# A graph kernel on one core: which blocks are kept in the first sweep, how the gate bias is added, and how the last cell is split

**Trace summary.** How to read it: one execution, slowest core, us unless ns; L and a number is a source line. 1 busy time by engine, 2 the same in 40 slices (tenths; PEclk the granted TensorE clock), 3 DMA queues, 4 the chain that set the end, 5 groups by cost and what they waited for, 6 DMA issues and landing times.

```text
span 2680.0 us, 24125 instructions
## 1 busy us (share of the span) xinstructions
PE 2370.3 (88%) x8714; PEld 983.9 (37%) x8714; DVE 1038.3 (39%) x1231; ACT 1600.4 (60%) x1312; POOL 95.1 (4%) x188
## 2 busy tenths in 40 slices
PE   1446776889999999999999999999999998999995
PEld 0111222223444444444444433444444343444332
DVE  6899999999311111331001132220120234423323
ACT  5777777787566753766676323344344565656762
POOL 3000000000000000000000130000000110000000
PEclk9957877899999999999999999999999999999997
DMA  9999999999988888988888697666656775668871
GB/s 356 421 422 421 421 421 420 421 421 400 418 306 301 300 302 314 422 323 334 340 331 329 232 415 289 226 216 240 231 214 241 261 303 218 264 237 322 338 308 41
DMA packets 126574, 853.55 MB, mean 318 GB/s; under 512 B 22272, under 2 KB 22432, under 8 KB 23024
## 3 DMA queue, kind: packets, MB, share of 16 engines
q1 hardware_dynamic: 125344, 851.53, 81.8%
q0 software_dynamic: 1104, 0.41, 0.1%
HBM read 849.78 MB, written 2.10 MB: 318 GB/s over the span
## 4 chain that ended last, share of the span: by engine, by line
PE 65%; DVE 25%; DMA 3%; ACT 3%; issue 3%; SPq 1%; DVEq 1%; ACTq 0%; POOL 0%
PE odd L543 21%; PE even L543 20%; DVE ring L1005 19%; PE even L535 6%; PE tail L580 6%; DMA ring<-in_adj_t 3%; PE mid L535 2%; PE mid L774 2%; DVE v L1005 2%; PE tail L535 2%; ACT signs L840 1%; PE odd L580 1%; DVE stat L1005 1%; PE mid L573 1%; PE mid L776 1%
## 5 line engine op out<-in xcount | busy, mean ns | idle before, releaser
L840 ACT ACTIVATE signs<-ring 128x2048 f16<-128x2048 f32 x512 | 958.6, 1904 | 388.3 <-PE tail L580 198.2
L1005 DVE TENSOR_TENSOR ring<-ring 128x2048 f32<-128x2048 f32 x248 | 568.4, 2292 | 50.6 <-DMA ring<-in_adj_t 29.8
L543 PE MATMUL odd<-ring,X 128*128 128x512 f32 x1344 | 581.8, 592 | 0.0
L543 PE MATMUL even<-ring,X 128*128 128x512 f32 x1280 | 557.0, 595 | 2.5 <-DVE X L1005 2.5
L535 PE MATMUL even<-ring,X 128*64 128x512 f32 x2304 | 551.3, 620 | 3.0 <-DMA ring<-in_adj_t 1.5
L846 ACT ACTIVATE signs<-ring 128x2048 f16<-128x2048 f32 x256 | 488.7, 1909 | 18.8 <-issue 0.4
L543 PEld LDWEIGHTS odd<-ring,X 128*128 128x128 f32 x1344 | 254.6, 190 | 315.2 <-issue 313.2
L543 PEld LDWEIGHTS even<-ring,X 128*128 128x128 f32 x1280 | 243.3, 191 | 305.0 <-issue 303.4
L561 PE MATMUL odd<-signs,ones_h 128*32 128x512 f16 x1024 | 121.3, 486 | 196.7 <-ACT signs L840 196.6
L535 PEld LDWEIGHTS even<-ring,X 128*64 128x64 f32 x2304 | 156.4, 141 | 297.3 <-issue 291.1
L1005 DVE TENSOR_TENSOR U<-odd,PT 64x512 f32<-64x512 f32 x10 | 6.9, 686 | 528.9 <-PE odd L543 528.9
(11 more groups left out here) (171 smaller groups left out, 1266.6 us busy)
## 6 DMA issues: line engine op xcount, KB each, us to landing
ring<-in_adj_t SPq DMA_DIRECT2D x808, 1024.0 KB, 7.7
X<-in_x SPq DMA_DIRECT2D x1, 2048.0 KB, 22.7
out_y<-X SPq DMA_DIRECT2D x8, 256.0 KB, 7.6
w_edge<-in_wihe POOLq DMA_DIRECT2D x1, 96.0 KB, 8.3
w_rest<-in_wihn POOLq DMA_DIRECT2D x1, 48.0 KB, 9.2
v<-in_bihe POOLq DMA_DIRECT2D x3, 0.8 KB, 9.5
v<-in_bihn POOLq DMA_DIRECT2D x3, 0.8 KB, 9.2
v<-in_bhhe POOLq DMA_DIRECT2D x3, 0.5 KB, 9.0
```

The costliest lines, as they stand in the source:

```text
L543: last = nc.tensor.matmul(into[:, h * HALF:h * HALF + HALF], X[:, k_tile + kk, :], src[:, kk, h * HALF:h * HALF + HALF], start=first and k ...
L840: nc.scalar.activation(signs[:, (SIGN_NO[t] - 1) % SIGN_SLOTS, :, :], ring[:, SLOT[t], :, :], ACT.Sign)\
L1005: return do(*operands)
```

**Timings so far.**

- time, median of 3 runs: 2687.56 us (2682.36 to 2687.72)
- profiled execution: its own time, its span: 2681.76 us, 2680.0 us
- TensorE (PE) busy: 2370.3 us, 88%
- ScalarE (ACT) busy: 1600.4 us, 60%
- VectorE (DVE) busy: 1038.3 us, 39%
- loads of the matrix: 808 of 1 MB, 318 GB/s over the span
- last 60 us of the span: TensorE busy 28.1 us, DMA share 0.02

**Reference program.**

```python
def _L0_gnn_ref(g_data, g_adj, W):
    a = g_adj + jnp.eye(n)
    deg = a.sum(axis=1)
    dinv = jnp.where(deg > 0, deg ** (-0.5), 0.0)
    return (dinv[:, None] * a * dinv[None, :]) @ g_data @ W
def _L1_gnn_ref(t, x, A):
    outer = 0.01 * jnp.sum(x * (A @ x), axis=1, keepdims=True)
    return 1.0 - 0.1 * x - outer
def _L2_gnn_ref(x, adj, W_weight, W_bias):
    h_k = jax.nn.relu((adj with 1 added on the diagonal) @ x @ W_weight.T + W_bias)
    return h_k / (jnp.linalg.norm(h_k, axis=1, keepdims=True) + EPS)
def _L3_gnn_ref(h, node_adj, edge_adj, ...):      # both are adj; A = adj without its diagonal
    node_support = concatenate([(A > 0) @ h, (A < 0) @ h])
    edge_output = gru_cell(node_support, h, w_ih_e, w_hh_e, b_ih_e, b_hh_e)
    edge_support = gat(h, A, A, W_gat, a_gat)      # softmax over positive, negative and zero entries, then (att * A) @ (h @ W)
    node_output = gru_cell(edge_support, h, w_ih_n, w_hh_n, b_ih_n, b_hh_n)
    return d_edge[:, None] * edge_output + d_node[:, None] * node_output
x = _layernorm(x + _L0(x, adj)); x = _layernorm(x + _L1(x, adj)); x = _layernorm(x + _L2(x, adj)); x = _layernorm(x + _L3(x, adj))
```

**Patch.**

- Sweep 1 visits the upper blocks from right to left and keeps the block just right of the diagonal too, beside the diagonal block, until the degrees of its column are known; the product for layer 0 is then made in sweep 1. Sweep 2 no longer visits these blocks as pairs; rows 4 and 5 are done alone in it, and layer 1 of these blocks is done alone in sweeps 2 and 3. The matrix is loaded in 812 tiles where there were 808. The ring has 18 slots, of which four are later taken by other buffers.
- The gates: the bias is no longer multiplied in on TensorE but added by VectorE while it reads the bank; the columns that both inputs share are arranged so that 192 + 448 columns are multiplied where there were 512 + 256 (and 512 of the bias). One tanh for a whole cell follows on ScalarE.
- The last row's cell is done in two halves.
- In sweep 4 the sign sums are kept within the chain, between asking for the square root and using it.
- The features x are loaded row by row, and most weights later, during sweep 1. A test for negative entries stands after the first row of sweep 5.

```diff
 NEG_INF = -9000000000000000.0
 SLOPE = 0.2
-SLOTS = 14
+SLOTS = 18
 ACC_SLOT = 13
+LATE_SLOT = 14
+PT_SLOT = 16
 SIGN_SLOTS = 4
+LEFT_BANKS = 3
...
+CELLS = [(p, 0, SB // P) for p in range(ROWS - 1)] + [(ROWS - 1, 0, G // 2), (ROWS - 1, G // 2, G)]
+
+
+CELL_AT = [5, 8, 11, 14, 17, 22, 29]
+
...
     for r in range(ROWS):
-        for c in range(r + 1, ROWS):
+        for c in range(ROWS - 1, r + 1, -1):
             visit(1, r, c, "scan1")
         for c in range(r):
             visit(1, r, c, "scan1")
-        visit(1, r, r, "keep", 0)
-
-    visit(2, 4, 5, "alone", 0)
-    visit(2, 6, 7, "alone", 0)
-    for r in range(5, -1, -1):
-        for c in range(ROWS - 1, r, -1):
-            if (r, c) != (4, 5):
-                visit(2, r, c, "pair")
-
-    visit(3, 4, 5, "alone", 1)
-    visit(3, 6, 7, "alone", 1)
-    visit(3, 0, 0, "alone", 1)
-    visit(3, 1, 1, "alone", 1)
-    visit(3, 2, 2, "alone", 1)
+        for c in range(min(r + 1, ROWS - 1), r - 1, -1):
+            visit(1, r, c, "keep", 0)
+
+    def alone(sweep, layer, *blocks):
+        for r, c in blocks:
+            visit(sweep, r, c, "alone", layer)
+
+    alone(2, 0, *FIRST_ALONE)
+    for r in range(3, -1, -1):
+        for c in range(ROWS - 1, r + 1, -1):
+            visit(2, r, c, "pair")
+        if r == 2:
+            alone(2, 1, (6, 7))
+        if r == 1:
+            alone(2, 1, (5, 6), (5, 7))
+
+    alone(3, 1, (4, 7), (4, 6), (0, 0), (0, 1), (1, 2), (1, 1), (2, 3), (2, 2))
     for r in range(1, ROWS):
-        if r >= 3:
-            visit(3, r, r, "alone", 1)
+        if r == 4:
+            alone(3, 1, (4, 5))
+        if r >= 4:
+            alone(3, 1, (r, r))
         for c in range(r):
             visit(3, r, c, "pair")
-
-    for r in (6, 5, 7, 4, 3, 2):
-        visit(4, r, r, "alone", 2)
+        if r == 1:
+            alone(3, 1, (3, 4), (3, 3))
+
+    alone(4, 2, *((r, r) for r in (6, 5, 7, 4, 3, 2)))
     visit(4, 6, 7, "pair")
     visit(4, 5, 7, "pair")
-    visit(4, 1, 1, "alone", 2)
+    alone(4, 2, (1, 1))
     visit(4, 5, 6, "pair")
-    visit(4, 0, 0, "alone", 2)
+    alone(4, 2, (0, 0))
     for r in range(4, -1, -1):
         for c in range(ROWS - 1, r, -1):
...
+def kept_tiles(col):
+
+    rows = [r for r in (col - 1, col) if r >= 0]
+    if col == ROWS - 1:
+        rows.reverse()
+    return [(visit_at(1, r, col) * Q + q, r) for r in rows for q in range(Q)]
...
-            for vis in VISITS[:FIRST_OF[5]]:
+            for vis in VISITS[:EXTRA_AFTER + 1]:
                 load(vis)
-                if vis.n == 0:
-                    sp.dma_start(X[:, :, D:2 * D], x_in.rearrange("p (t c) -> p t c", t=TILES)).then_inc(x_loaded, 16)
-                    sp.dma_start(diag[:, :], diag_in).then_inc(x_loaded, 16)
+                if vis.sweep == 1 and vis.n % ROWS == 1:
+                    r = vis.row
+                    sp.dma_start(X[:, tiles(r), D:2 * D], x_in.rearrange("p (t c) -> p t c", t=TILES)[:, tiles(r), :])\
+                        .then_inc(x_loaded[r], 16)
...
+            def put_late(dst, src):
+                pool.dma_start(dst, src).then_inc(late_loaded, 16)
+
+            put_late(b2_sb, b2.partition_broadcast(P))
+            for n, (bih, bhh) in enumerate(((bihe, bhhe), (bihn, bhhn))):
+                at = n * 4 * D
+                put_late(bias[:, at:at + D], bih[2 * D:3 * D].partition_broadcast(P))
+                put_late(bias[:, at + D:at + 3 * D], bih[0:2 * D].partition_broadcast(P))
+                put_late(bias_state[:, n, D:4 * D], bhh.partition_broadcast(P))
+            put_late(w_edge[:, 0:D], wihe[:, 2 * D:3 * D])
+            put_late(w_edge[:, D:3 * D], wihe[:, 0:2 * D])
+            put_late(w_rest[D:P, 0:3 * D], whhe)
+            put_late(w_rest[0:D, 3 * D:4 * D], wihn[:, 2 * D:3 * D])
+            put_late(w_rest[0:D, 4 * D:6 * D], wihn[:, 0:2 * D])
+            put_late(w_rest[D:P, 4 * D:7 * D], whhn)
...
+            def kept_product(t, r, col):
+
+                into = left_sums[r % LEFT_BANKS]
+                arrived(t)
+                product_alone(ring[:, SLOT[t], :, :], 0, col * G + t % Q * KK, into, t == visit_at(1, 0, 0) * Q)\
+                    .then_inc(pe_used, 1)
+                if t == last_tile(visit_at(1, col, col)) and col < ROWS - 1:
+                    add_own(r, into)
...
                         t = vis.n * Q + q
                         if vis.col < r:
                             arrived(t)
-                            product_alone(ring[:, SLOT[t], :, :], 0, vis.col * G + q * KK, left_sums[r % 2],
+                            product_alone(ring[:, SLOT[t], :, :], 0, vis.col * G + q * KK, left_sums[r % LEFT_BANKS],
                                           vis.col == 0 and q == 0).then_inc(pe_used, 1)
                         pe.wait_ge(act_seen, ACT_NO[t])
                         counts(count_sums[r % 2], sign_slot(t), k == 0 and q == 0).then_inc(signs_used, 1)
-                    if k == 1 and r:
-                        kept_diagonal(r - 1)
-                        turn_row_counts(r - 1)
+                        j = k * Q + q - KEPT_FROM
+                        if j == 0 and kept:
+                            pe.wait_ge(x_made[0], r)
+                        if 0 <= j < len(kept):
+                            kept_product(kept[j][0], kept[j][1], r - 1)
+                        if j == 8 and kept:
+                            turn_row_counts(r - 1)
                 if r == 0:
                     pe.wait_ge(weights_loaded, 16 * WEIGHT_LOADS)
...
+            def kept_last_column():
+
+                pe.wait_ge(x_made[0], ROWS)
+                add_own(ROWS - 1, left_sums[(ROWS - 1) % LEFT_BANKS])
+                for t, r in kept_tiles(ROWS - 1):
+                    kept_product(t, r, ROWS - 1)
...
-            def cell_gates(p):
+            def cell_gates(u):
+                p, g0, g1 = CELLS[u]
                 r = LAST_ROWS[p][0]
-                pe.wait_ge(et_copied, p + 1)
-                for g in range(G):
-                    bank = mid[:, g % 2 * HALF:g % 2 * HALF + HALF]
-                    if g >= 2:
-                        pe.wait_ge(gates_read, p * G + g - 1)
-                    nc.tensor.matmul(bank, ET[:, g, :], w_rest[:, :], start=True, stop=False)
-                    nc.tensor.matmul(bank, ones16[0:2 * CQ + 2, :], gate_b16[:, :], start=False, stop=False)
-                    nc.tensor.matmul(bank[:, 0:4 * D], ST[:, r, g * P:g * P + P], w_edge[:, :], start=False, stop=True)\
-                        .then_inc(gates_made, 1)
+                pe.wait_ge(et_copied, u + 1)
+                pe.wait_ge(late_loaded, 16 * LATE_LOADS)
+                for g in range(g0, g1):
+                    into = cell_bank(u)[:, g % 2 * HALF:g % 2 * HALF + HALF]
+                    if g >= g0 + 2:
+                        pe.wait_ge(gates_read, gates_before(u) + g - g0 - 1)
+                    nc.tensor.matmul(into[:, 0:3 * D], ST[:, r, g * P:g * P + P], w_edge,
+                                     start=True, stop=False, skip_group_check=True)
+                    nc.tensor.matmul(into[:, D:8 * D], ET[:, g, :], w_rest,
+                                     start=False, stop=True, skip_group_check=True).then_inc(gates_made, 1)
...
+            def cell_resets(u):
+                p, g0, g1 = CELLS[u]
+                act.wait_ge(gates_read, gates_before(u + 1))
+                nc.scalar.activation(gates[:, g0:g1, :, D:3 * D], gates[:, g0:g1, :, D:3 * D], ACT.Tanh, scale=0.5)\
+                    .then_inc(rz_made, 1)
...
                     stt(w[:, :, :], v[:, :, :], 0.0, v[:, :, :], ALU.max, ALU.mult)
                     total(stat[0][:, :], w[:, :, :])
                     ask_root(stat[0][:, :], 1e-30, None, ALU.max)
+                    if (sweep, row) in PAIR_ROWS:
+                        keep_signs(row)
                     wait(root_given, asked[0])
...
                 ended = ENDED_BY.get(vis.n)
                 if ended is not None and ended != (4, 0):
                     chain(*ended)
-                    if ended in PAIR_ROWS and ended[0] == 4:
-                        keep_signs(ended[1])
...
+                parts = [slice(0, SB)] if p < ROWS - 1 else [slice(0, HALF), slice(HALF, SB)]
+                for part in parts:
+                    tt(ST[0:D, r, part], ST[0:D, r, part], wide_tmp[0:D, part], ALU.add)
+                    stt(ST[0:D, r, part], sums[0:D, part], 1.0 / H_SCALE, ST[0:D, r, part], ALU.mult, ALU.add)\
+                        .then_inc(sp_made, 1)
...
+            def read_gates(u):
+                p, g0, g1 = CELLS[u]
+                for g in range(g0, g1):
+                    wait(gates_made, gates_before(u) + g - g0 + 1)
+                    tt(gates[:, g, :, :].rearrange("p n c -> p (n c)"),
+                       cell_bank(u)[:, g % 2 * HALF:g % 2 * HALF + HALF], bias, ALU.add).then_inc(gates_read, 1)
+
+            def candidates(u):
+                mine = gates[:, nodes(u)[0], :, :]
```

(173 more changed lines are left out.)

556 lines of the change are left out of this document (270 added, 286 removed).

**Outcome.** Faster: a run takes 3.2% less time than it did.

The changed kernel takes 2598.95 us (median of four runs, 2594.11 to 2602.42) against 2684.96 us before (four runs as well) on the same chip: 0.9678 of the time, 95% interval 0.9655 to 0.9702, or 86 us less. That lies 7 us from the forecast. The sum came out; several of its terms did not, and that their errors cancelled was luck.

The account below looks back on a forecast made before the run. Loads were taken to pace sweep 1 (640 us) and TensorE to bound the kernel after it; terms of −34, +5, −28, −28, −6 and +10 us sum to −81 us, giving 2606 us, range 2572 to 2655 us.

Parts of the forecast that it names:

- The block products moved out of sweeps 2 and 3: Behind sweep 1, eight shared visits go (−111 us), nine alone ones and one more kept block come (+77 us): −34 us.
- Sweep 1 hardly pays: Sweep 1 absorbs the moved products in TensorE's idle time, except in its last row: +5 us.
- A pile of chains at the start of sweep 2: Four chains of VectorE follow each other at the start of sweep 2 and hold up the first pairs: +10 us.
- The gates: Gates lose the bias product (24.7 us) and 128 of 768 float32 columns (about 17 us); counted as −28 us.
- The strongest way to a slower kernel: TensorE waits for VectorE at every gate and chain, and alone blocks' loads starve it: 2705 us; chance of slower 0.05.
- The sign sums and the cells' inputs: Signs kept during the root's wait and the cells' inputs placed later end TensorE waits: together −28 us.
- The wait of 19.1 us ahead of the sign products: TensorE's wait ahead of the sign products, 19.1 us, ends by keeping the signs during the root's wait.
- The wait for the cells' inputs: TensorE's wait for the cells' inputs: placing them later ends most of 21.1 us.
- The last cell in halves: At the kernel's end, the last cell in halves overlaps some of the closing 60 us: −6 us.

**Why the prediction was right, and where its terms were off.**

The outcome, 86 us less, has three main causes, each shown by a run that put one of them back. Sign sums kept within the chain of sweep 4: with them kept after it the kernel took 2626.2 us, 27 us more. Fewer columns in the gates: with the old widths and a third product as wide as the bias product 2625.9 us, 27 us more (21.5 us more in sweep 5 of the two profiles). The blocks beside the diagonal kept in sweep 1: without that 2614.4 us, 15.5 us more. The other 16 us or so were not undone one by one; the traces show 4.7 us of them at the closing cell and 6.4 us of waits of TensorE for ScalarE's signs in sweep 5 that are gone.

- **The block products moved out of sweeps 2 and 3, forecast −34 us.** Right in kind: 43.0 us by the stretches, and 43.2 us came back when it was undone. A block done alone, for one layer, was priced at 7.7 us, a mean that takes in sweep 1, which runs at a granted clock of 0.84; in sweeps 2 and 3, where it was to be paid, it takes 7.0 us. With 7.0 us the same sum gives −41 us.
- **Sweep 1 hardly pays, forecast +5 us.** This was the step that failed: TensorE began sweep 2 22.5 us later. The step held that TensorE's products fit into the time in which it waits for loads; it counted TensorE's work, but not the slots of the ring that the kept blocks occupy until that work is done. The loads lost their pace at the beginnings of rows 6 and 7, where up to twelve kept tiles leave three or four slots free: there the ninth tile landed 27.5 and 30.3 us after the first, against 21.1 and 20.8 us with only the diagonal blocks kept. With the second block held and its products left out the two beginnings stayed slow (27.0 and 29.5 us), and with eight slots taken away and no product added row 7's did too (29.1 us). Row 6's did not (21.7 us), but there the row began with a block that is not multiplied; in the changed kernel the trace shows the loads of row 6 waiting for TensorE's first product of the row. A better start hid little of the cost: the ninth tile of the sweep landed 12.3 us earlier, but with x put back whole 8.5 us of that went and the last tile landed only 2.0 us later, so most of it is given back row by row. And 4.6 us are no load's: the last tile landed 17.9 us later, TensorE's first block of sweep 2 began 22.5 us later, since it now needs the degrees of the last row.
- **A pile of chains at the start of sweep 2, forecast +10 us.** VectorE's steps at the ends of rows were to hold up the first shared blocks. It did not come: TensorE is busy for 314.8 of the 314.8 us of sweep 2. This and the two terms above, 17.5 us of cost too little, 10 us too much and 9 us of gain not counted, made up for each other to within 2 us. That is luck.
- **The gates, forecast −28 us.** Right in kind, and near in size: one gate takes 1.08 us for 1.51, which would make 27.5 us for 64, and putting the old widths back cost 26.9 us; but in the two traces the gates of all cells together took 77.6 us for 99.6, 22.0 us less. The strongest way to a slower kernel had been TensorE waiting at every gate and for loads between alone blocks: VectorE's evictions held it up for 3.1 us in all, and loads of the matrix for 1.1 us.
- **The sign sums and the cells' inputs, forecast −28 us together.** The sum is nearly right, its parts are not. The wait of 19.1 us ahead of the sign products was worth 27 us, since the products behind each wait run at a lower granted clock (16 of them in 4.95 us at 0.72 in the mean, 0.50 at first, instead of 3.62 us at 1.00). The Trainium skill, "TensorE: Matmul & The Clock Gate", Part 1, says that the lower clock is the array's default and that activity releases it; the trace agrees, 0.50 at first behind a wait and 1.00 ahead of it and further on. The wait for the cells' inputs, 21.1 us, was expected to go for the most part and fell only to 13.8 us: its new place is behind the next block's product, but TensorE still waits there for VectorE's softmax, eight times instead of five. Ahead of the last cell it fell by 1.6 us alone, from 13.5 to 11.9 us; the rest counts with the last cell.
- **The last cell in halves, forecast −6 us.** From the end of the last sign product to the end it is 48.3 us for 53.0: −4.7 us.

**What to carry to other kernels.**

When work is moved into a stage with idle TensorE time, count the buffers it holds there as well as the time it needs, and ask what gives each buffer back: here, with few slots free, the loads stopped until TensorE had done a row's first product. A wait of TensorE can cost more than itself: five waits of about 4 us, 19 us in all, were worth 27 us here, because the products behind them began at the lower clock. That was more than keeping seven more blocks (15.5 us net). And a forecast whose sum fits should still be checked by stage.

**What the runs showed of the hardware that was not expected.**

The load of x, 2 MB in pieces of 256 bytes, held up the queue it was put on. Before the change the next transfer, the small diagonal, took SyncE 19.16 us to issue, and the fifth tile landed 16.3 us after the fourth (12.0 us in the changed kernel with x put back whole, where the diagonal goes by another queue):

```profile
0.81 2.22 SPq L403 DMA_DIRECT2D ring<-in_adj_t  x4
3.07 0.66 SPq L410 DMA_DIRECT2D X<-in_x  x1
3.77 19.16 SPq L411 DMA_DIRECT2D diag<-in_diag  x1
22.98 14.97 SPq L403 DMA_DIRECT2D ring<-in_adj_t  x12
```

Loaded in eight parts, each 256 KB part of x delays the tile behind it by about 1.1 us (3.6 us between two tiles instead of 2.5), some 240 GB/s where the tiles run at 420. The Trainium skill, "DMA: Bandwidth & Descriptors", Specifications, gives 512 bytes as the least transfer for full rate; the trace agrees. In eight parts x costs about as much as whole: 8.8 us against 9.5 us in the changed kernel with x put back whole.
